# Two small attentions in 64-row halves of heads, with joint exponentials and the trial mask on VectorE

**Profile.** One profiled execution on the slowest core, in us unless ns is written; L12 is line 12 of the kernel. 1 busy time (PEld: TensorE's weight loads), 2 busy tenths in 40 slices (PEclk: granted clock), 3 DMA queues, 4 the chain that ended last, 5 costly groups with the idle time before them and its releaser, 6 DMA issues. The chain is left out here.

```text
span 2303.1 us, 39037 instructions
## 1 busy us (share of the span) xinstructions
PE 1954.1 (85%) x12097; PEld 1216.2 (53%) x12097; DVE 1590.8 (69%) x3396; ACT 1152.6 (50%) x2099; POOL 761.9 (33%) x500
## 2 busy tenths in 40 slices
PE   6699999569999999999624369999986599998998
PEld 4267777336666666666412233444445334443776
DVE  5969999545555656565488667676737577774898
ACT  1055555236666666666412123666653246666554
POOL 0347776325565555555300020000014200000665
PEclk9999999779999999999857667999998689999999
DMA  1056666100000000000000041101032500110664
GB/s 41 0 128 145 151 144 144 42 3 1 3 2 2 0 2 2 0 2 0 11 0 0 9 140 19 30 17 24 14 67 48 145 15 15 28 28 2 154 150 104
DMA packets 56434, 105.48 MB, mean 46 GB/s; under 512 B 10132, under 2 KB 38324, under 8 KB 49192
## 3 DMA queue, kind: packets, MB, share of 16 engines
q1 hardware_dynamic: 55640, 103.76, 19.7%
q10 hardware_dynamic: 720, 0.79, 0.1%
HBM read 89.90 MB, written 14.55 MB: 45 GB/s over the span
## 5 line engine op out<-in xcount | busy, mean ns | idle before, releaser
L1306 POOL TENSOR_TENSOR a_e_lo_sb<-a_e_sb,a_e_hi_sb 128x1024 fp32r<-128x1024 f32 x192 | 351.5, 1835 | 325.6 <-ACT a_e_hi_sb L1448 323.8
L1989 ACT ACTIVATE a_e_sb<-a_ps 128x512 f32<-128x512 f32 (+3 forms) x784 | 343.9, 495 | 220.7 <-PE a_ps L1877 122.7
L2061 DVE TENSOR_REDUCE a_neg_max_sb<-a_pm 128x1 f32<-128x512 f32 (+3 forms) x768 | 382.1, 551 | 100.8 <-PE a_pm L1838 65.7
L989 POOL TENSOR_TENSOR e_hidden_sb<-e_prod_sb,e_share_sb 128x512 f32<-128x512 f32 x224 | 336.5, 1522 | 158.6 <-DVE e_prod_sb L953 124.4
L1836 PE MATMUL a_pm<-a_k_sb,a_q_sb 96*128 96x512 bf16 (+3 forms) x768 | 256.2, 351 | 26.5 <-DMA a_k_sb<-a_k_parts 22.4
L962 DVE TENSOR_TENSOR e_hid_lo_sb<-e_hidden_sb,e_hid_hi_sb 128x512 fp32r<-128x512 f32 x224 | 268.3, 1200 | 0.1
L1874 PE MATMUL a_ps<-a_q_sb,a_k_sb 97*128 97x512 bf16 (+3 forms) x768 | 246.1, 333 | 5.9 <-ACT a_e_sb L1989 5.4
L1463 ACT ACTIVATE a_e_sb<-a_ps 128x1024 f32<-128x1024 f32 x192 | 155.4, 809 | 174.8 <-PE a_ps L1359 174.8
L915 ACT ACTIVATE e_silu_sb<-e_pg 128x512 f32<-128x512 f32 x224 | 134.0, 598 | 197.5 <-PE e_pu L845 197.4
L1795 POOL COPY a_vv_sb<-a_v_sb 128x288 f32 (+1 forms) x16 | 7.1, 454 | 548.7 <-PE a_po L1905 478.8
L953 DVE TENSOR_TENSOR e_prod_sb<-e_pu,e_silu_sb 128x512 f32<-128x512 f32 x224 | 153.5, 685 | 26.0 <-ACT e_silu_sb L915 26.0
(11 more groups left out here) (332 smaller groups left out, 4003.7 us busy)
## 6 DMA issues: line engine op xcount, KB each, us to landing
e_share_sb<-e_shares SPq DMA_DIRECT2D x112, 512.0 KB, 6.3
e_gu_sb<-in_e_w SPq DMA_DIRECT2D x56, 128.0 KB, 5.4
a_q_parts<-a_q_part_sb SPq DMA_DIRECT2D x24, 256.0 KB, 3.3
a_q_sb<-a_q_parts SPq DMA_DIRECT2D x64, 96.0 KB, 3.1
e_dn_sb<-in_e_w SPq DMA_DIRECT2D x56, 64.0 KB, 6.0
a_k_parts<-a_k_part_sb SPq DMA_DIRECT2D x12, 256.2 KB, 4.0
a_k_sb<-a_k_parts SPq DMA_DIRECT2D x32, 96.1 KB, 3.3
a_k_parts<-a_k_part_sb SPq DMA_DIRECT2D x12, 256.0 KB, 3.7
```

Of the source, the lines that this page charges most:

```text
L989: nc.gpsimd.tensor_tensor(hidden[:, g, :], prod[g % 2][:, :], share[par][:, columns(g)], ALU.mult).then_inc(hidden_done, 1)
L1306: nc.gpsimd.tensor_tensor(e_lo[slot][:, :, lo:], e[slot][:, :, lo:], e_hi[slot][:, :, lo:].bitcast(F32), ALU.subtract).then_inc(e_split, 1)
L1989: nc.scalar.activation(e[st % E_RING][:, g, lo:], ps[n % RING][:, lo:], ACT.Exp, scale=scale).then_inc(exp_done, 1)
L2061: nc.vector.tensor_reduce(out=dst, in_=bank[:, 0:hi], op=ALU.max, axis=AX.X, negate=True).then_inc(trial_read, 1)
```

**Old kernel.**

| | before |
|---|---|
| median of 3 runs | 2300.39 us |
| the profiled execution's own time | 2304.71 us |
| its span | 2303.1 us |
| mean granted TensorE clock | 0.915 |
| TensorE busy (share of the span) | 1954.1 us (85%) |
| VectorE busy | 1590.8 us (69%) |
| ScalarE busy | 1152.6 us (50%) |
| GpSimd busy | 761.9 us (33%) |
| exponentials of the small attentions, first and last start | 1408.4 and 2120.5 us |

**Reference program.**

```python
# layer 3 (layer 2 the same, after a concatenated null key and value that no mask hides)
Q, K, V = (heads(W_Q), heads(W_K), heads(W_V))          # 2 x 16 x 1024 x 8
scores = jnp.einsum('bhqd,bhkd->bhqk', Q, K) / D_HEAD ** 0.5
causal = jnp.triu(jnp.full((S, S), -jnp.inf, dtype=scores.dtype), k=1)
probs = jax.nn.softmax(scores + causal, axis=-1)
out = jnp.einsum('bhqk,bhkd->bhqd', probs, V)
return out.transpose(0, 2, 1, 3).reshape(B, S, D_MODEL) @ W_o
```

**Modification.** The form of `stage_attend` without `h.small`, which the build did not use, is gone. For the small attentions:

- Four heads are two slots (J = 2) of two heads: head x of a slot lies on partitions 64x to 64x+48, and its scores and its trials are matmuls on these 48 (49 with the maximum) rows. The diagonal mask of the scores is four 64-row matmuls for two heads.
- The scores of a slot go to two neighbouring banks, and one exponential reads both. There are two such pairs, three single trial banks, and one result bank; results are turned through the trial banks, in a fixed order of body items.
- The upper mask of the trials is no matmul any more: VectorE's `tensor_tensor_reduce` adds it and takes the maximum, and carries the maximum of the keys to the left. A one-element fill goes ahead of each.
- Values are weighed two steps after their scores (LAG 2 instead of 1), with four buffers of exponentials instead of three; the trials run four slots ahead of the unit's end (DELAY 4).
- Of the first unit only the trials of half 0 come before its scores.
- The null value is copied by GpSimd instead of a DMA, and queries and keys come in by 4 DMAs a unit instead of 8.

```diff
 class Heads:
+    G, J, OUT_ROWS = 4, 2, 32
+    MAX_ROW = 48
...
-        self.q_sb = [s.sb(f"{tag}_q{i}", [P, terms, 2, G, GRP], self.part) for i in range(2)]
-        self.k_sb = [s.sb(f"{tag}_k{i}", [P, terms, G, SEQ + 32 * self.null], self.part) for i in range(2)]
+        self.q_sb = [s.sb(f"{tag}_q{i}", [P, J, 2, GRP], BF16) for i in range(2)]
+        self.k_sb = [s.sb(f"{tag}_k{i}", [P, J, SEQ + self.first_key], BF16) for i in range(2)]
...
+    LAG, E_RING, BANKS, DELAY = 2, 4, 3, 4
...
+        trials += [("max", j, t, part) for t in range(half * HT, (half + 1) * HT) for part in range(half + 1) for j in range(J)]
...
+    own_at = {n: [m] for n, m in enumerate(asked[NSLOT - DELAY:])}
+    own_at[DELAY] = [turn_at[1]]
+    next_at = {n + DELAY: [m] for n, m in enumerate(asked[:NSLOT - DELAY])}
...
-        ps = [s.ps(f"{tag}_ps{i}", [P, GRP]) for i in range(RING)]
-        pm = [s.ps(f"{tag}_pm{i}", [P, GRP]) for i in range(RING)]
-        po = [s.ps(f"{tag}_po{i}", [P, GRP]) for i in range(2)]
+        pairs = [s.ps(f"{tag}_pair{i}", [P, 2, GRP]) for i in range(2)]
+        banks = [s.ps(f"{tag}_bank{i}", [P, GRP]) for i in range(BANKS)]
+        po = s.ps(f"{tag}_po", [P, GRP])
...
         def _(pe):
-            def try_max(i, b, n):
+            def try_max(i, b, at, one, is_last=False):
...
-                    ins = nc.tensor.matmul(bank[:, 0:hi - lo], lhs, k[b][0:lead, 0, g, lo:hi], start=True, stop=not diag)
-                    if diag:
-                        ins = nc.tensor.matmul(bank[:, t * P - lo:hi - lo], ident_b[:, :], above_b[:, :], start=False, stop=True)
+                    ins = nc.tensor.matmul(bank[:, 0:hi - lo], q[b][rows, j, t // HT, t % HT * P:(t % HT + 1) * P],
+                                           k[b][rows, j, KEYS + lo:KEYS + hi], start=True, stop=True)
...
             def score(i, b, n):
...
+                pe.wait_ge(exp_done, NSLOT + u * NSLOT + n - 1)
...
+                    for x in range(2):
+                        rows = head_rows(x, ROWS)
+                        ins = nc.tensor.matmul(pair[:, x, lo:], k[b][rows, j, KEYS + t * P:KEYS + (t + 1) * P], q[b][rows, j, half, lo:],
+                                               start=True, stop=not diag)
+                    for half_of in range(2) if diag else ():
+                        for x in range(2):
+                            rows = head_rows(x, 64)
+                            ins = nc.tensor.matmul(pair[:, x, lo:lo + P], halves_b[rows, 0, half_of, :], halves_b[rows, 1, half_of, :],
+                                                   start=False, stop=half_of == 1)
...
-                    nc.scalar.activation(e[st % E_RING][:, g, lo:], ps[n % RING][:, lo:], ACT.Exp, scale=scale).then_inc(exp_done, 1)
+                        nc.scalar.activation(e[e_at[st]][:, 2 * j:2 * j + 2, lo:], got[:, :, lo:], ACT.Exp, scale=scale).then_inc(exp_done, 1)
...
-                    nc.vector.tensor_reduce(out=dst, in_=bank[:, 0:hi], op=ALU.max, axis=AX.X, negate=True).then_inc(trial_read, 1)
+                if kind == "max" and on_diagonal(m):
+                    j, t, part = what
+                    lo, hi = trial_keys(m)
+                    nc.vector.memset(mark[:, 16 + 2 * m + x:17 + 2 * m + x], 0.0)
+                    ins = nc.vector.tensor_tensor_reduce(
+                        out=dump[:, 0:hi - lo], in0=bank[:, 0:hi - lo], in1=above[:, GRP - (hi - lo):], scale=-1.0,
+                        scalar=neg_max_left[:, x, j, t % HT:t % HT + 1] if part else -MASKED, op0=ALU.add, op1=ALU.min,
+                        accum_out=neg_max[t // HT][:, x, j, t % HT:t % HT + 1])
+                elif kind == "max":
+                    j, t, part = what
+                    ins = nc.vector.tensor_reduce(out=neg_max_left[:, x, j, t % HT:t % HT + 1], in_=bank[:, :], op=ALU.max, axis=AX.X, negate=True)
```

More of the change, by code:

```diff
@@ L1015, in __init__ @@
[L1015 to L1020, removed]
@@ L1022, in hold @@
-    def hold(self, s):
-        tag, G, terms = self.tag, self.together, 1 if self.small else 2
-        self.q_sb = [s.sb(f"{tag}_q{i}", [P, terms, 2, G, GRP], self.part) for i in range(2)]
-        self.k_sb = [s.sb(f"{tag}_k{i}", [P, terms, G, SEQ + 32 * self.null], self.part) for i in range(2)]
[L1028 to L1033, removed]
+        self.keys = SEQ + 2 * null
@@ L1051, in fill @@
             if self.null:
-                fills += [(k[96:97, 0, :, self.keys:], 0.0), (self.v_null_sb[b][:, :, :], 0.0)]
+                fills += [(k[:, :, 0:64], 0.0)]
         for n, (rows, value) in enumerate(fills):
@@ L1068, in stage_project_small @@
         full = {n: s.sb(f"{tag}_{n}_full", [P, BATCH, SEQ if n == "q" else h.keys]) for n in "qk"}
+        first = {"q": 0, "k": h.keys - SEQ}
         rest = {n: s.sb(f"{tag}_{n}_rest", list(full[n].shape)) for n in "qk"}
@@ L1093, in _ @@
                 for b in range(BATCH):
-                    with nc.allow_non_contiguous_dma(reason="the null key is a column"):
-                        sp.dma_start(full["k"][:, b, SEQ:SEQ + 1], c.dram[f"{tag}_k_null"]).then_inc(loaded, 16)
+                    with nc.allow_non_contiguous_dma(reason="the null key is two columns"):
+                        sp.dma_start(full["k"][:, b, 0:2], c.dram[f"{tag}_k_null"]).then_inc(loaded, 16)
+            if rope:
+                sp.dma_start(h.v_null_all[:, :, :], c.dram[f"{tag}_v_null"]).then_inc(stored, 16)
             load_route(sp)
-            n = 0
+            n = 16 * h.null
             for i, (name, parts, rows) in enumerate((("q", Q_PARTS, h.q), ("k", K_PARTS, h.k))):
@@ L1548, in _, with stage_attend @@
                 take_out(last, 1, p)
[L1554 to L1572, removed]
+def stage_attend(c, h, scale):
+    nc, tag, G, J, W = c.nc, h.tag, h.G, h.J, h.width
+    KT, HT = SEQ // P, GRP // P
+    LOOPS = HEADS // G
+    KEYS = h.first_key
+    NULL, MAX_ROW, ROWS = KT, h.MAX_ROW, h.MAX_ROW + 1
+    LAG, E_RING, BANKS, DELAY = 2, 4, 3, 4
     steps = []
@@ L1589, in stage_attend @@
     turn_at = [trials.index(("turn", half)) for half in range(2)]
[L1590 to L1598, removed]
+    NT = len(trials)
+    asked = [m for m in range(NT) if m not in turn_at]
+    assert len(asked) == NSLOT
+    own_at = {n: [m] for n, m in enumerate(asked[NSLOT - DELAY:])}
+    own_at[DELAY] = [turn_at[1]]
@@ new lines, in stage_attend @@
+    body = [one for n in range(NSLOT) for one in body_at[n]]
+    last_body = [one for one in body if one[0] != "next"] + [("late", 1, 0)]
+    B = len(body)
+    P0 = next(at for at, one in enumerate(body) if one[0] == "next")
+    M0 = B - P0
+    place = {is_last: {one: at for at, one in reversed(list(enumerate(of)))} for is_last, of in ((False, body), (True, last_body))}
+    shifts = [at for at, one in enumerate(body) if one[0] == "out" or one[0] == "next" and one[1] == turn_at[0]][:-B % BANKS]
@@ new lines, in stage_attend, with done_at @@
+    FIRST = 1 + next(at for at, one in enumerate(body) if one[0] == "next" and one[1] == turn_at[0])
+    waiting = [("early", at) for at in range(FIRST, B)] + body
+    normal = {one: n for n in range(NSLOT) for one in body_at[n]}
+    first_at = {}
+    for n in range(NSLOT):
+        first_at[n] = []
+        while waiting and len(first_at[n]) < 5 and normal.get(waiting[0], 0) <= n:
+            first_at[n].append(waiting.pop(0))
+    assert not waiting
+    def done_at(of, half, is_last):
+        return max((place[is_last and kind == "own"][kind, m, 1] - (B if kind == "next" else 0))
+                   for kind, items in (("own", own_at), ("next", next_at)) for ms in items.values() for m in ms if m in asked
+                   and (trials[m][1] if trials[m][0] == "null" else trials[m][2] // HT) == half)
@@ L1617, in stage_attend @@
[L1617 to L1623 removed]
+        e += [s.sb(f"{tag}_e_null{half}", [P, 2, GRP]) for half in range(2 * h.null)]
@@ L1676, in trials_by @@
-        def trials_by(n):
-            start, end = (0.22, 1.18) if h.small else (0.04, 0.9)
-            passed = n // NSLOT + sum(slot_columns(m) + OVERHEAD for m in range(n % NSLOT + 1)) / sum(slot_columns(m) + OVERHEAD for m in range(NSLOT))
-            work = [trial_columns(m) + OVERHEAD for m in range(NT_ALL)]
-            due = (passed - start) / (end - start) * sum(work)
-            return sum(1 for m in range(NT_ALL) if sum(work[:m]) < due)
-        assert trials_by(NSLOT - G) > turn_at[0] and (h.small or trials_by(NSLOT - 1) == NT_ALL) and trials_by(NSLOT + slot_end[H0 - 1] - 1) == NT_ALL
@@ new lines, in stage_attend, with head_rows, index, wait_read @@
+        out_copied, inverted = s.sem(f"{tag}_out_copied"), s.sem(f"{tag}_inverted")
+        block = s.block()
+        last = LOOPS - 1
+        QK_LOADS, V_PLACED = 64, 1 + h.null
+        def head_rows(x, count):
+            return slice(64 * x, 64 * x + count)
+        def index(u, at):
+            return M0 + u * B + at
+        def wait_read(eng, u, at):
```

(98 more changed lines are left out.)

538 lines of the change are left out of this document (194 added, 344 removed).

**After the run.** New time over old: 1.0251, so slower.

The changed kernel takes 2361.4 us (median of 4 runs, 2346.75 to 2363.04) beside 2300.15 us for the kernel before on the same chip: 1.0251 times as long, with a 95% interval of 1.0217 to 1.0286. That is 61 us slower, where 68 us faster was forecast. Its runs spread over 16 us; those of the kernel before spread over 1.6 us. The spread goes with the granted clock of TensorE: the fastest run had a mean clock of 0.878, the slowest 0.870.

The account below looks back on a forecast made before the run. VectorE was to replace TensorE as bound: 27 or 28 us plus 2.5 between banks per unit, 8 units and 4 us of ends per stage, gaining 64 us, 68 with the shorter start: 2232 us, between 2196 and 2278.

Parts of the forecast that it names:

- 68 us faster was forecast: Whole kernel: 64 us gained in the two small attentions, and a little more from the first unit's shorter lead.
- the prediction's sum: Small attentions: 29.5 and 30.5 us per unit, 8 units a stage, plus some 4 us of start and end each.
- TensorE was the bound, and the change takes it off: Small attentions: TensorE, busy 275.8 of 289 and 251.7 of 263 us, falls to about 22 us per unit.
- VectorE becomes the bound at 27 us a unit: Small attentions: VectorE takes the masks over and needs 27 us per unit, 28 with null keys.
- Two and a half us for coming and going between the banks: Each unit: 2.5 us added for three trial banks, one result bank and in-order TensorE.
- the forecast 29.5: Small attentions: 29.5 us per unit without null keys, from VectorE's 27 us and 2.5 us between banks.
- The clock stays where it was: Small attentions: the sum gave no cost to TensorE's granted clock, 0.99 before the change.
- strongest way to the other side: Small attentions: TensorE, waiting at each bank, gets a lower clock; 36 us per unit, kernel 2332 us; chance of slower 0.08.
- Four us of start and end, and a little gain from a shorter start: Each small attention: some 4 us of start and end; the first unit no longer follows all its trials, gain 68 not 64.
- Nothing on program code: VectorE's loop: the prediction had no term for loading program code.
- the 64 us of the forecast: The two small attentions: 240 and 248 us against 263 and 289, a gain of 23 plus 41 us.

**Why the prediction was wrong.**

The main cause: TensorE, whose matmuls now run in pairs on 64 rows each and no longer fill its time, lost its full clock, which the prediction's sum took to stay as it was. In the two stages the granted clock fell from 0.99 to 0.85, that is from 11 to 181 us at 1.2 GHz. What such a microsecond costs was read inside one kernel, from units with the same instructions: 38.0 us at clock 1.00 against 51.4 us at 0.67, and 32.25 us against 34.80 us at 0.90, some 0.35 to 0.4 us each. Whole runs of one kernel say about the same: the changed kernel took 2346.75 us at a mean clock of 0.878 and 2363.04 us at 0.870, which is 0.39 us for each microsecond more at the lower level, and a kernel with more VectorE work 2372.8 us at 0.878 and 2419.6 us at 0.850, 0.32 us each.

For the 170 us more of the profiled run that makes 60 to 68 us, more than the 42 us by which this run was slower. The three other runs, with 27 to 42 us more at the lower level, were 14 to 16 us slower again; with them the medians are 61 us apart. The product is worked out; no run held the clock at full with all else the same. What comes nearest is the run with each trial matmul issued twice: in the six steady units of layer 2 (all but the first and the last) the clock rose from 0.83 to 0.93 and the time only from 238 to 239 us, in spite of the added work.

A second cause overlaps with it: with VectorE's program written out instead of looped, the kernel took 2335.9 instead of 2361.4 us. So 25 us came with the loop, whose jumps back held VectorE up for 3.3 to 3.8 us four times, each time beside loads of program code. Why the clock of this kernel was low is not shown by it, for the written-out kernel had nearly as much time at the lower level (563 against 573 us in the profiled runs).

Point by point:

- *TensorE was the bound, and the change takes it off, with some 22 us of work per unit by columns.* The first half was right: a steady unit of layer 3 before took 33.5 us with TensorE busy for 32.4 us of it (34.8 us on average over six). The second failed: after, TensorE was busy for 27.2 us of a unit of 32.25 us at full clock, not 22, and with its trial matmuls issued twice (3.84 us more by columns, 5.1 by busy time) a unit at full clock took 35.2 us. It was still on the path.
- *VectorE becomes the bound at 27 us a unit.* The size was right: it was busy for 26.2 us. But VectorE had hardly less to do before: the kernel before had 25.5 us of VectorE work in a steady unit, not the 22.4 that an average over the whole stage gives, and with plain maxima and the mask back on TensorE it was 26.0 us. Nor is it the bound alone: with 4.7 us of VectorE work added a unit of layer 3 grew by 2.7 us, and those of layer 2 hardly at all.
- *Two and a half us for coming and going between the banks.* This step failed: the engines cover each other less. At full clock the unit took 32.25 us instead of the forecast 29.5, so 6 us of it lie outside VectorE's 26.2. A reading of it that fits, but was not tried: with three trial banks each engine runs at most three trials ahead, and each sets the pace in some slots. Leaving the turning of the results out altogether gave back only 1.3 us of it, so the single result bank is not the main part; which slots hold the rest was not isolated.
- *The clock stays where it was.* The sum put the clock at no cost and gave no reason for it, and this is the step that turned the sign: it was worth some 60 to 68 us in the profiled run. The prediction had it as its strongest way to the other side, at 36 us per unit and 2332 us, with a chance of 0.08. The steady units came to 39.4 us (layer 2) and 36.4 us (layer 3) on average in the profiled run, and the first ones to 47 and 48 us. The waits between TensorE and VectorE, which the prediction itself put into the unit with 2.5 us, were the sign to give that far more weight. The Trainium skill, "TensorE: Matmul & The Clock Gate", section "A second HAM failure mode: psum-queue depth-cycling", tells of a kernel that cycles through PSUM banks with short idle times between groups of matmuls and swings between the two clocks. By that section, the trace agrees: clock 0.95, 0.87 and 0.68 in units of the same work.
- *Four us of start and end, and a little gain from a shorter start.* From the first trial to the second unit it took 65.5 and 63.5 us instead of 61.7 and 60.1 us. The shorter lead was eaten by a first unit at half clock for 20 and 35 us. With TensorE kept at full clock up to the unit's start, it fell within 10 us.
- *Nothing on program code.* VectorE's loop had grown from 56 to about 120 recorded instructions per unit. No row of the kernel before showed that this could cost anything.

The ledger of the profiled runs: the two stretches grew by 51 us. The lower clock explains some 65 us and the idle time of the four stalls at most 14 us; what is left, some 28 us of gain, is what the change bought at equal clock, against the 64 us of the forecast. Of the 115 us between forecast and outcome more than half is thus the clock; most of the rest is the unit that was longer than forecast at full clock (32.25 us in layer 3 against 29.5). The 28 us are an estimate that hangs on the price of the clock; that a steady unit of layer 3 took 34.8 us on average before, at clock 1.00, and 32.25 us after, at 1.00, points the same way.

What stays open is what in a unit draws the clock down. It fell after the stalls at the jumps, and it also fell in units without one, in stretches where TensorE was recorded as busy for four fifths of the time or more. Whether matmuls on 64 rows weigh less there than those on 128 was not tried by itself, nor were the joint exponentials, the later values and the single result bank taken back one by one.

**What to carry to other kernels.**

Where TensorE is saturated at full clock and a change leaves it waiting for another engine in every slot, price the same unit at half clock too, at some 0.35 to 0.4 us for each microsecond there, before counting a gain. Two in-order engines that hand over three small banks may both be on the path; test which one counts by adding work to each in turn, stage by stage, and compare at equal clock. Count the instructions of a loop body when work moves to another engine, and look whether the instruction queue falls silent once the loop is running.

**What the runs showed of the hardware.**

- A jump back in a grown loop on VectorE cost 3.3 to 3.8 us of idle time, with loads of 8 KB on the instruction queue beside it; written as straight code the same instructions, with 8 loads in 205 us instead of 11 in 170 us, stalled nothing.
- The low clock can hold under a busy engine: 50.6 us of TensorE work in a unit of 51.4 us at a mean clock of 0.67, while the same unit elsewhere in the loop ran at 1.00 and 38.0 us. And with 32 matmuls of 128 rows and 512 columns back to back, from 1385.0 to 1394.7 us, it went from 0.50 (1375 to 1390 us) to 0.99 (1390 to 1400 us).
- Runs of one kernel then differ: four runs of the changed kernel spread over 16 us, four with more VectorE work over 47 us, where the kernel before spread over 1.6 us on the first chip. The mean clock goes with it, from 0.878 to 0.870 and from 0.878 to 0.850, at 0.39 and 0.32 us for each microsecond at the lower level.
- VectorE's plain maximum and its masked one cost nearly the same in a full unit (26.0 and 26.2 us of busy time).
